# Relu statistics of the outer layers moved ahead of the second residual

**Profiler page.** The page is one execution under the profiler, slowest core; times in us unless marked ns, Lnnn a source line. Parts: engine busy times, 40 slices in busy tenths (PEclk is TensorE's granted clock), DMA queues, the critical chain, the costliest instruction groups (busy, mean ns, idle before and its releaser), DMA issues.

```text
span 1663.0 us, 35626 instructions
## 1 busy us (share of the span) xinstructions
PE 1577.4 (95%) x10736; PEld 1452.5 (87%) x10752; DVE 1365.2 (82%) x4027; ACT 1229.9 (74%) x2441; POOL 882.6 (53%) x728
## 2 busy tenths in 40 slices
PE   3699999999999999999999999999999999999994
PEld 3699999999999999999999989898989898888884
DVE  6689898989887878788888788888888875887774
ACT  2687878787877777777777777777777764787784
POOL 2355555555554545454545356666666666445544
PEclk9799999999999999999999999999999999999997
DMA  5210101010101000000000110101010101122111
GB/s 177 90 63 32 63 32 63 32 63 6 46 7 39 6 13 6 13 6 13 6 13 6 58 45 19 38 19 38 19 38 19 38 14 51 52 76 74 64 52 51
DMA packets 54505, 64.75 MB, mean 39 GB/s; under 512 B 2624, under 2 KB 47168, under 8 KB 54336
## 3 DMA queue, kind: packets, MB, share of 16 engines
q1 hardware_dynamic: 54464, 64.25, 11.8%
HBM read 51.66 MB, written 12.58 MB: 39 GB/s over the span
## 4 chain that ended last, share of the span: by engine, by line
PE 73%; DVE 14%; ACT 7%; issue 3%; POOL 1%; DVEq 1%; ACTq 0%; DMA 0%; POOLq 0%; SPq 0%
PE y_ps L825 11%; PE y_ps L823 11%; PE y_ps L824 11%; PE z_ps L823 7%; PE z_ps L824 7%; PE z_ps L825 7%; PE s_ps L823 4%; PE z_ps L867 3%; PE s_ps L825 3%; PE s_ps L824 3%; DVE pt_lo L1167 2%; DVE stats L1037 2%; DVE relu_stats L1066 2%; ACT w_raw L639 2%; ACT vec L757 1%
## 5 line engine op out<-in xcount | busy, mean ns | idle before, releaser
L823 PE MATMUL y_ps<-w_hi,gt_hi 128*128 128x256 f32 x1536 | 439.5, 286 | 0.0
L824 PE MATMUL y_ps<-w_lo,gt_hi 128*128 128x256 f32 x1536 | 435.6, 284 | 0.0
L825 PE MATMUL y_ps<-w_hi,gt_lo 128*128 128x256 f32 x1536 | 435.4, 283 | 0.0
L672 ACT ACTIVATE z_ps<-z_ps,b_col 128x512 f32<-128x512 f32 x384 | 254.2, 662 | 169.8 <-PE z_ps L825 155.3
L823 PE MATMUL z_ps<-ht_hi,w_hi 128*128 128x512 f32 x768 | 305.1, 397 | 11.6 <-DVE ht_lo L1196 10.6
L824 PE MATMUL z_ps<-ht_lo,w_hi 128*128 128x512 f32 x768 | 300.7, 392 | 0.0
L825 PE MATMUL z_ps<-ht_hi,w_lo 128*128 128x512 f32 x768 | 299.6, 390 | 0.0
L824 PEld LDWEIGHTS y_ps<-w_lo,gt_hi 128*128 128x128 f32 x1536 | 295.6, 192 | 1.9
L823 PEld LDWEIGHTS y_ps<-w_hi,gt_hi 128*128 128x128 f32 x1536 | 295.6, 192 | 1.9
L825 PEld LDWEIGHTS y_ps<-w_hi,gt_lo 128*128 128x128 f32 x1536 | 295.5, 192 | 0.0
L488 POOL TENSOR_TENSOR h_bias<-h,vec 128x1024 f32 (+1 forms) x48 | 115.3, 2402 | 331.6 <-DVE neg_max L1159 281.2
(11 more groups left out here) (123 smaller groups left out, 3738.1 us busy)
## 6 DMA issues: line engine op xcount, KB each, us to landing
h_bias<-in_adj SPq DMA_DIRECT2D x19, 512.0 KB, 3.6
state<-in_x SPq DMA_DIRECT2D x16, 512.0 KB, 3.6
mask<-mask_store SPq DMA_DIRECT2D x32, 256.0 KB, 2.7
w_raw<-in_x SPq DMA_DIRECT2D x16, 512.0 KB, 3.5
out_x<-state SPq DMA_DIRECT2D x16, 512.0 KB, 3.0
w_raw<-in_adj SPq DMA_DIRECT2D x13, 512.0 KB, 4.4
w_raw<-in_w SPq DMA_DIRECT2D x12, 512.0 KB, 4.5
mask_store<-mask SPq DMA_DIRECT2D x16, 256.0 KB, 4.2
```

What stands on the lines that cost most here:

```text
L672: nc.scalar.activation(z_ps[:, f % RING, :], z_ps[:, f % RING, :], ACT.Gelu, bias=b1_col[:, bass.ds(l * FB + f, 1)]).then_inc(g_done, 1)
L823: nc.tensor.matmul(out_ap, l_hi, r_hi, start=(first and n == 0), stop=False)
L824: nc.tensor.matmul(out_ap, l_hi, r_lo, start=False, stop=False)
L825: ins = nc.tensor.matmul(out_ap, l_lo, r_hi, start=False, stop=(last and n == len(pairs) - 1))
```

**Old kernel.**

| what | value |
|---|---|
| time, median of 3 | 1666.32 us |
| profiled execution: its own time | 1664.76 us |
| profiled execution: span | 1663.0 us |
| TensorE matmul busy | 1577.4 us (95%) |
| VectorE busy | 1365.2 us (82%) |
| ScalarE busy | 1229.9 us (74%) |
| GpSimd busy | 882.6 us (53%) |
| relu statistics of one unit in the trace (at 313.88 us) | four bn_stats 1.41 us, four bn_aggr 0.38 us, 1.80 us in all |
| TensorE's wait for a gt_lo in the last unit of the last layer (at 1387.46 us) | 0.99 us |
| mean granted TensorE clock | 0.984 |

**Reference program.**

```python
h = relu(layernorm(x))                              # statistics of x: "relu statistics"
for l in range(3):                                  # all in float32
    s = leaky(si[:, :, None] + sj[:, None, :] + attn_b[l], 0.2)
    attn = softmax(where(mask, s, -inf))
    h1 = layernorm(h + attn @ h) * g1[l] + beta1[l]
    ff = gelu(h1 @ W1[l] + b1[l]) @ W2[l] + b2[l]
    h = layernorm(h1 + ff) * g2[l] + beta2[l]       # statistics: the unit's own moments
x = x + h
h = relu(layernorm(x))                              # relu statistics again
Wh = h @ W
# masked attention, of which only the 16 largest entries of a row are kept:
x = x + elu(top16(softmax(mask(leaky(e_src + e_dst)))) @ Wh)
```

**Patch.** In `complete` the statistics of the entering unit (first layer) or of a finished one (last layer) are taken between ht_lo and the second residual. In the last layer they are those of the unit two back, not one; unit 13's statistics then follow alone behind the last `complete`, and GpSimd makes its roots in the same shifted order, with one more call of `relu_root` ahead of `add_input(14)`.

```diff
--- before.py
+++ after.py
@@ -555,17 +555,18 @@
                                         ALU.add).then_inc(x1_done, 1)
 
             def last_step(d, follows=True):
-                t, first = t0 + d, isinstance(d, int) and d == 0
+                t = t0 + d
                 if follows:
                     attend(t + 2)
                 gather_scale(last, t + 1)
                 gather_bias(last, t + 1, follows, ahead=True)
-                if not first:
+                if not (isinstance(d, int) and d == 0):
                     add_input(d - 1)
-                feed_scale(last, t, None if first else GROUPS + d - 1)
+                feed_scale(last, t, None if isinstance(d, int) and d < 2 else GROUPS + d - 2)
 
             last_step(0)
-            with pool.Fori(1, GROUPS - 2) as d:
+            last_step(1)
+            with pool.Fori(2, GROUPS - 2) as d:
                 last_step(d)
 
             def final_mask(d, slot, k):
@@ -594,6 +595,7 @@
                     final_mask(k + 2, p, (k + 2) // 2)
 
             last_step(GROUPS - 2, follows=False)
+            relu_root(2 * GROUPS - 3)
             add_input(GROUPS - 2)
             final_mask(0, 0, 0)
             feed_scale(last, UNITS - 1, relu_norm=2 * GROUPS - 2)
@@ -1284,12 +1286,12 @@
                     least(t + 2)
                 if gathers:
                     h_low(t + 1)
-                residual2(t, 1)
-                norm2_moments(t)
                 if enters:
                     enter(t + AHEAD)
                 if final is not None:
                     final_moments(final)
+                residual2(t, 1)
+                norm2_moments(t)
 
             dve.wait_ge(ident_set, 1)
             enter(0)
@@ -1345,14 +1347,16 @@
                     norm2(t)
                 last_of_layer(l)
             last, t0 = LAYERS - 1, (LAYERS - 1) * GROUPS
-            complete(t0, l_after=last)
-            begin(t0 + 1)
-            norm2(t0)
-            with dve.Fori(1, GROUPS - 2) as g:
-                complete(t0 + g, l_after=last, final=g - 1)
+            for t in (t0, t0 + 1):
+                complete(t, l_after=last)
+                begin(t + 1)
+                norm2(t)
+            with dve.Fori(2, GROUPS - 2) as g:
+                complete(t0 + g, l_after=last, final=g - 2)
                 begin(t0 + g + 1)
                 norm2(t0 + g)
-            complete(UNITS - 2, final=GROUPS - 3)
+            complete(UNITS - 2, final=GROUPS - 4)
+            final_moments(GROUPS - 3)
             begin(UNITS - 1, gathers=False)
 
 
```

**After the run.** New time over old: 0.9956, so close to no change.

The changed kernel takes 1659.93 us (median of 6 runs, 1654.21 to 1662.0) against 1666.32 us (median of 6, 1665.21 to 1668.3): ratio 0.9956, 95% interval 0.9938 to 0.9974, so 6.4 us less by the medians. The profiled execution took 1657.9 us; its span is 1656.1 us, 6.9 us less than the span before.

A forecast was written before the change was run, and what follows sets the result against it. TensorE was taken to set the pace. Gains of 13 x 0.5 + 13 x 0.55 = 13.7 us, less 4 us at the last unit, left 9.7 us: 1656.6 us predicted, 1651.5 to 1662.0 holding it 8 times in 10.

The forecast's parts named there:

- The outer layers will fall to the middle layer's pace, for pt_lo comes earlier by more than the stop: First and last layer: pt_lo 0.9 to 1.8 us earlier after y_ps, units at 27.51 us, gaining 13.7 us in all.
- The statistics use time in which VectorE only waits for y_ps: Outer layers, ahead of the second residual: 1.8 us of statistics move where VectorE idled 0.93 us (first) or 1.86 us (last).
- At the last unit the statistics of unit 13 must wait for GpSimd's shift of unit 12, and the first gt_lo comes 4 us later: Last unit: VectorE waits until about 1383.4, then spends 1.8 us on statistics, so gt_lo starts about 4 us later.
- All of the 4 us are lost: Last unit: TensorE already waited 0.99 us for a gt_lo, so the whole 4 us delay counts as lost time.
- Nothing else is lost: Whole kernel: the sum held no loss besides the last unit's 4 us, leaving a gain of 9.7 us.
- The rival by which the residual is pushed back as far as the work came forward: Outer layers: pace stays, only the 4 us loss remains, giving 1670.3 us; slower by over 0.2% had chance 0.05.

**Why the prediction was right.**

The main cause: in the outer layers TensorE, which sets the pace, stopped once in a unit (two graphs in one layer), because VectorE made pt_lo, the operand of the aggregation, behind 1.8 us of relu statistics. The change took these statistics out of pt_lo's way; the unit fell from 27.97 us (first layer) and 28.05 us (last layer) to the 27.51 us of the middle layer, which has no statistics, and the waits of the weight loader for pt_lo from 29 to 3. TensorE's stretch around that stop became 0.47 us shorter in the first layer and 0.56 us in the last, which is the whole gain of a unit, 0.46 and 0.55 us. That gave 13.0 us. At the last unit of the last layer a new wait of VectorE for GpSimd gave back 4.2 us, and another 1.8 us went in the final attention, most of it with a slow stretch of TensorE's clock, so that 6.9 us were left in the two traces and 6.4 us in the medians (1666.32 to 1659.93 us).

Point by point:

- *The outer layers will fall to the middle layer's pace, for pt_lo comes earlier by more than the stop.* Right, to a hundredth: 27.50 to 27.51 us in both. Foreseen was a gain of 13.7 us (13 units at an estimated 0.5 us and 13 at 0.55 us); it was 5.96 us in the first layer (13 times 0.46) and 7.05 us in the last (13 times 0.54). The small error is the first layer's estimate, made from the weight loader's wait: that wait is longer than what the unit loses by it (about 0.62 against 0.46 us in the first layer, 0.71 against 0.55 us in the last). The distance of the residuals, 27.97 against 27.51 us, would have given 0.46.
- *The statistics use time in which VectorE only waits for y_ps.* True of the trace (the idle time of 0.93 and 1.86 us ahead of the residual is gone), but this was not what the gain hung on. With the statistics left behind the residual and merely put behind pt_lo, VectorE kept its 1.00 us of idle time, and the kernel still took 1653.94 us, with units of 27.6 us. The idle time is a place where the work does no harm; the gain is that pt_lo doesn't stand behind it.
- *At the last unit the statistics of unit 13 must wait for GpSimd's shift of unit 12, and the first gt_lo comes 4 us later.* Right, with the wait itself: VectorE stood 3.71 us, and gt_lo followed the residual by 8.40 us (1372.40 - 1364.00) where it had been 4.38 us (1381.28 - 1376.90), 4.02 us later. One buffer holds these statistics, and the relu root of unit 12 starts on GpSimd only after the root of the second norm, which needs moments that VectorE has just made; so two engines wait on each other in turn. The working was looser than its result: it let the wait end at 1383.4 us, for which it names no row, beside the shift's end of 1383.80 us that it quotes, and with the latter the delay would have been 4.3 us.
- *All of the 4 us are lost.* The last unit grew by 4.16 us, but that it came so near is luck, for it is made of two pieces. TensorE's wait for gt_lo grew by 2.73 us (0.99 to 3.72), less than gt_lo's delay; the other 1.4 us fall together with the granted clock, which stood at 0.50, 1.2 GHz, for some 3 us after the stop, where before the change it stayed at 1.00 through this unit.
- *Nothing else is lost.* Here the sum lacked a term: another 1.84 us went in the final attention. TensorE waited there 2.10 us for the second attention mask from GpSimd, where it had waited 0.62 us, but the mask was not later: it was ready 16.86 us after the last residual, and 16.83 us before the change. Before the change TensorE's clock stood at 0.50 ahead of this wait, where slow products only shorten it. After the change the clock stood at 1.00 there, TensorE came to the wait 1.5 us sooner, and the 0.50 fell on the products behind the mask, where nothing hides it: from the first product behind the mask to the first of the next step it took 15.10 us instead of 13.55, 1.55 of the 1.84 us. All six traces agree: the clock is slow behind the mask in the two kernels that have the new wait in the last unit, and ahead of it in the four that haven't. Why the slow stretch moves with that wait is not shown. With unit 13's statistics moved to a place where VectorE idles, and their root behind the first mask, the last unit took 24.52 us, the final attention 261.5 us as before the change, and the kernel 1651.29 us.
- *The rival by which the residual is pushed back as far as the work came forward.* The residual was pushed back, in the first layer by 0.88 us (it starts 1.07 instead of 0.19 us after the last product of y_ps), in the last layer by 0.01 us. But pt_lo came 1.86 us nearer to the residual (3.17 instead of 5.03 us behind it), so that in the first layer 0.98 us were left, more than the loader's wait of 0.62 us.
- *Each layer alone.* With only the first layer's statistics moved the kernel took 1661.05 us, with only the last layer's 1662.63 us, where the kernel before took 1665.91 us beside them. Of the change's gain the first layer's part is clean; the last layer's part pays for the last unit. By the medians the two gains, 4.9 and 3.3 us, make more than the whole change's 6.0 us; single units at the changes of layer differ by as much with the clock.

The predicted 9.7 us thus became 13.0 - 6.0 - 0.1 = 6.9 us in the traces (0.1 us is the difference of the stretch between the outer layers): the gain and the wait at the last unit were the ones foreseen; the loss was 6.0 and not 4 us, and some 3 us of it (1.4 and 1.55) go with TensorE's clock, which the prediction didn't consider.

The Trainium skill, page "DVE: scalar operands, raw-bit mode, write accounting and state across instructions", section "5. Flops that outlive an instruction", states in passing that VectorE's queue is one queue worked in order. The trace agrees: the gt_lo that TensorE needed stood at 1372.40 us behind the statistics that waited until 1370.39 us, and with the statistics moved away it ran 0.09 us after the moments.

**What to carry to other kernels.**

Before asking whether idle time can be filled, ask what stands in an engine's queue ahead of the operand that the pace-setting engine stops for; moving side work behind that operand, or ahead of a wait that comes anyway, was worth nearly the same here (units of 27.55 to 27.6 and of 27.5 us). When work is shifted by one iteration, look at the last iteration by itself: there two of it meet, and a buffer that was free in steady state (here the one set of relu statistics) makes a wait between engines. The distance between equal instructions of neighbouring units gives the gain of a unit better than the sum of waits does. And when a wait has grown, look whether its end came later or its beginning sooner: here the mask came at the same time, and TensorE's clock was what had changed.

**What the runs showed of the hardware.**

TensorE's clock made single units differ by 1.5 us and more from trace to trace, where the kernels' code is the same. At a change of layer 32 matmuls of one column run (from 489.82 us for 4.64 us in the changed kernel's trace), and while they run the granted clock may fall to 0.50, though TensorE shows as busy throughout. In the changed kernel (windows of 1 us: PE, PEld, DVE, ACT and POOL busy, then the clock as a share of 2.4 GHz, the DMA share and GB/s):

```profile
491.00:492.00 1.00, 1.00 (x11) 1.00 (x11) 0.96 (x4) 1.00 (x2) 0.00 (x0) 1.00 0.00 0
493.00:494.00 1.00, 1.00 (x6) 1.00 (x6) 1.00 (x2) 0.98 (x2) 0.00 (x0) 0.50 0.00 0
498.00:499.00 1.00, 1.00 (x7) 1.00 (x6) 0.00 (x0) 0.00 (x0) 0.00 (x0) 0.50 0.96 314
```

And in the kernel before, at the same place:

```profile
498.00:499.00 1.00, 1.00 (x11) 1.00 (x10) 1.00 (x2) 1.00 (x2) 0.00 (x0) 0.98 0.00 0
499.00:500.00 1.00, 1.00 (x6) 1.00 (x6) 1.00 (x2) 0.98 (x2) 0.00 (x0) 0.50 0.00 0
```

The slow stretch lasted almost 7 us in the one and some 3 us in the other, and the unit took 34.17 against 32.59 us. At the second change of layer the changed kernel kept 1.00 throughout and its unit took 30.92 us, against 32.41 us before. Over six traces (before, after and four experiments) the units at the two changes of layer took about 30.9, 32.4 to 32.6 or 34.0 to 34.2 us and nothing between; in the two traces compared here the two sums agree (65.00 and 65.09 us), so that the 6.9 us between them aren't touched.

A stop of TensorE was not always followed by the slow clock. In the last unit a stop of 0.99 us was not and one of 3.72 us was. Early in the final attention every trace has a stop of 2.07 us for ht_lo; behind it the clock fell to 0.50 in four of the six traces, and stayed at 1.00 in the two with the stop of 3.72 us some 30 us earlier.

The Trainium skill, page "TensorE: Matmul & The Clock Gate", section "Part 1: The HAM clock gate (the "warmup" mystery)", names two states of the gate, 1.2 and 2.4 GHz; the windows agree, with 0.50 and 1.00 and values between only where a window holds both.
